# Softmax maxima laid into PSUM by four 32-row matmuls per batch, ahead of the scores

## What was changed

The pass with the row maxima leaves `scores`. A new function `shifts` opens each batch with four matmuls of 32 rows, one for each of two tiles and two heads, each into its own PSUM bank. For them the maxima stand four times in `row_max`, once in each block of 32 partitions, which takes a second reduce into `neg_max` on each group and four loads of the mask instead of two. In b = 7 VectorE spreads the maxima before it reduces the second half of the batch's scores, not after.

```diff
@@ -755,6 +755,7 @@
     LEAD = BATCHES + 1
     RING = 8
     HALF = KT // 2
+    ROWS = P // (2 * BATCH)
     PAIRS_B = PAIRS // B
 
     ADDS = (6, 7)
...
@@ -778,7 +779,7 @@
         rsum = m.sb("rsum", [P, CH])
         normed = [m.sb(f"normed{n}", [P, CH]) for n in range(2)]
         maxes = [m.sb(f"maxes{n}", [P, 2, CT, 4]) for n in range(2)]
-        neg_max = m.sb("neg_max", [P, 2, DH])
+        neg_max = m.sb("neg_max", [P, 2, BATCH, ROWS])
         row_max = [m.sb(f"row_max{n}", [P, CH], F32R) for n in range(2)]
         ident = m.sb("ident3", [P, P])
         mask_sb = m.sb("mask_sb", [P, CT, P])
...
@@ -874,8 +875,8 @@
             sp.dma_start(ident[:, :], identity).then_inc(consts_in, 16)
             sp.wait_ge(mask_clear, 1)
             sp.sem_inc(passed4, 1)
-            for u in range(2):
-                sp.dma_start(mask_sb[DH * u:DH * u + CT, :, :], row_mask.rearrange("m (t q) -> m t q", q=P)).then_inc(consts_in, 16)
+            for r in range(2 * BATCH):
+                sp.dma_start(mask_sb[ROWS * r:ROWS * r + CT, :, :], row_mask.rearrange("m (t q) -> m t q", q=P)).then_inc(consts_in, 16)
             for n in (1, 2, 3):
                 load_q(0, n)
             load_v(0, 0)
...
@@ -933,22 +934,26 @@
                                           start=True, stop=True)
                 mm.then_inc(a_done, 1)
 
+            def shifts(t, i, c):
+
+                need(pe, exp_done, BATCH * t)
+                if c % BATCHES == 0:
+                    pe.wait_ge(row_set, group(i, c) + 1)
+                for j in range(BATCH):
+                    for u in range(2):
+                        r = slice(ROWS * (2 * u + j), ROWS * (2 * u + j + 1))
+                        nc.tensor.matmul(s_bank[j][:, u, :], ones_row[r, :], row_max[c // BATCHES % 2][r, :], start=True, stop=False)
+
             def scores(t, i, c, j):
 
                 g8, tile = c // BATCHES, BATCH * (c % BATCHES) + j
                 w, q = g8 // QC, CH * (g8 % QC)
                 keys = slice(P * tile, P * (tile + 1))
-                need(pe, exp_done, BATCH * t + j - 1)
                 for k_part, q_part in ((0, 0), (1, 0), (0, 1)):
                     for u in range(2):
                         head = slice(DH * u, DH * (u + 1))
-                        nc.tensor.matmul(s_bank[j][:, u, :], k_hl[w][head, k_part, keys], q_hl[head, q_part, q:q + CH],
-                                         start=(k_part == 0 and q_part == 0), stop=False)
-                if tile == 0:
-                    pe.wait_ge(row_set, group(i, c) + 1)
-                for u in range(2):
-                    head = slice(DH * u, DH * (u + 1))
-                    mm = nc.tensor.matmul(s_bank[j][:, u, :], ones_row[head, :], row_max[g8 % 2][head, :], start=False, stop=True)
+                        mm = nc.tensor.matmul(s_bank[j][:, u, :], k_hl[w][head, k_part, keys], q_hl[head, q_part, q:q + CH],
+                                              start=False, stop=(q_part == 1))
                 mm.then_inc(s_done, 1)
 
             def values(t, i, c, j):
...
@@ -993,17 +998,19 @@
             def maxima_rows(g):
 
                 if isinstance(g, int) and g == -1:
-                    pe.wait_ge(consts_in, 48)
+                    pe.wait_ge(consts_in, 80)
                     pe.wait_ge(consts_set, 1)
                     pe.wait_ge(blank_set, 2)
                 pe.wait_ge(negmax_set, g + 2)
                 need(pe, acc_done3, 2 * g)
                 for u in range(2):
-                    mm = nc.tensor.matmul(m_bank[DH * u:DH * (u + 1), 0:P], neg_max[:, u, :], ident[:, :], start=True, stop=True)
+                    mm = nc.tensor.matmul(m_bank[DH * u:DH * (u + 1), 0:P], neg_max[:, u, :, :].rearrange("p j r -> p (j r)"), ident[:, :], start=True, stop=True)
                 mm.then_inc(row_done, 1)
 
             def batch(t, i, c):
                 g, g8, b = group(i, c), c // BATCHES, c % BATCHES
+                if within(t, TOTAL):
+                    shifts(t, i, c)
                 if within(t + LEAD, TOTAL):
                     maxima(i, c, 0)
                 if within(t, TOTAL):
...
@@ -1066,8 +1073,9 @@
                     g = group(i, c)
                     dve.wait_ge(max_done, KT * (g + 1))
                     need(dve, row_done, g)
-                    nc.vector.tensor_reduce(neg_max[:, :, 0:CT], maxes[g8 % 2][:, :, :, :], AX.X, ALU.max, negate=True
-                                            ).then_inc(negmax_set, 1)
+                    for copy in range(BATCH):
+                        ins = nc.vector.tensor_reduce(neg_max[:, :, copy, 0:CT], maxes[g8 % 2][:, :, :, :], AX.X, ALU.max, negate=True)
+                    ins.then_inc(negmax_set, 1)
 
             def mix_experts(g, i, g8):
 
...
@@ -1134,6 +1142,9 @@
                 g, g8, b = group(i, c), c // BATCHES, c % BATCHES
                 if within(t + LEAD, TOTAL):
                     maxima(i, c, 0)
+                if b == 7 and within(g + 1, GROUPS):
+                    spread_rows(g, g8)
+                if within(t + LEAD, TOTAL):
                     maxima(i, c, 1)
                 if b in (1, 5) and within(g, GROUPS):
                     sum_pairs(i, c)
...
@@ -1143,8 +1154,6 @@
                     normalise(g, g8)
                 if b in (4, 6) and within(g - 1, GROUPS):
                     add_output(g, i, g8, (4, 6).index(b))
-                if b == 7 and within(g + 1, GROUPS):
-                    spread_rows(g, g8)
                 if b == 7 and within(g, GROUPS):
                     mix_experts(g, i, g8)
 
```

More of the change, by code:

```diff
@@ L1052, in _ @@
         def _(dve):
-            nc.vector.memset(neg_max[:, :, :], 0.0).then_inc(blank_set, 1)
+            nc.vector.memset(neg_max[:, :, :, :], 0.0).then_inc(blank_set, 1)
             nc.vector.memset(ones_sum[:, :], 1.0).then_inc(blank_set, 1)
@@ L1126, in spread_rows @@
                 if isinstance(g, int) and g == -1:
-                    dve.wait_ge(consts_in, 48)
+                    dve.wait_ge(consts_in, 80)
                 dve.wait_ge(row_done, g + 2)
```

## What the kernel has to compute

```python
xn = _layernorm(x)
q = (h @ w_down_q.T) @ w_up_q.T      # b, 16 heads, 2048, 64, rotary after it
k = (h @ w_down_kv.T) @ w_up_k.T
scores = jnp.einsum('bhqd,bhkd->bhqk', q, k) * scale
attn = jax.nn.softmax(scores, axis=-1)
out = jnp.einsum('bhqk,bhkd->bhqd', attn, v)
out = out.transpose(0, 2, 1, 3).reshape(b, s, H * DH) @ w_out.T + residual
x = x + out + expert_mix(xn)          # top 2 of 16 experts
```

## The kernel as it stood

| what | before |
|---|---|
| timed executions, median | 3343.33 us |
| profiled execution | 3346.14 us |
| its span | 3344.3 us |
| TensorE matmul (PE) busy | 3127.9 us, 94% |
| VectorE (DVE) busy | 2347.7 us, 70% |
| ScalarE (ACT) busy | 1231.8 us, 37% |
| GpSimd (POOL) busy | 2191.2 us, 66% |
| PE share of the chain that ended last | 68% |
| mean granted TensorE clock | 0.969 |

### Its profile

How to read it: one execution, slowest core, us unless ns; L and a number is a source line. 1 busy time by engine, 2 the same in 40 slices (tenths; PEclk the granted TensorE clock), 3 DMA queues, 4 the chain that set the end, 5 groups by cost and what they waited for, 6 DMA issues and landing times.

```text
span 3344.3 us, 54338 instructions
## 1 busy us (share of the span) xinstructions
PE 3127.9 (94%) x17796; PEld 1597.1 (48%) x17797; DVE 2347.7 (70%) x2890; ACT 1231.8 (37%) x1476; POOL 2191.2 (66%) x1065
## 2 busy tenths in 40 slices
PE   7866899986999999999989998999899999999998
PEld 4422455553455555445545554555455545555553
DVE  6666777765777777767767776777677767777774
ACT  3311222221444444434434443444344434444443
POOL 2153000003888888878878887888788878888887
PEclk9988999997999999999999999999999999999999
DMA  7789544543010101111110101010101010101000
GB/s 258 281 285 295 192 164 170 176 163 153 17 57 17 56 17 56 34 40 40 40 56 18 54 18 56 18 56 23 51 23 58 17 57 17 56 17 56 31 29 21
DMA packets 134545, 271.12 MB, mean 81 GB/s; under 512 B 13929, under 2 KB 66153, under 8 KB 129778
## 3 DMA queue, kind: packets, MB, share of 16 engines
q1 hardware_dynamic: 121202, 223.44, 19.0%
q10 hardware_dynamic: 5760, 23.07, 2.3%
q0 software_dynamic: 7296, 20.98, 1.9%
HBM read 137.41 MB, written 125.83 MB: 79 GB/s over the span
## 4 chain that ended last, share of the span: by engine, by line
PE 68%; DVE 5%; issue 4%; ACT 0%; POOL 0%; DMA 0%; DVEq 0%; POOLq 0%; ACTq 0%; SPq 0%
PE o_bank L964 25%; PE s_bank L945 19%; PE a_bank L932 10%; PE s_bank L951 6%; PE m_bank L989 4%; DVE maxes L1063 3%; PE m_bank L973 2%; DVE normed L1112 2%; PE m_bank L1002 1%; ACT probs L1046 0%; POOL sums L1181 0%; DMA k_hl<-qk_scratch 0%; DVEq L1062 0%; DVE acc L1081 0%; POOLq L763 0%
## 5 line engine op out<-in xcount | busy, mean ns | idle before, releaser
L1063 DVE TENSOR_REDUCE maxes<-a_bank 128x2 f32<-128x1024 f32 x1024 | 1253.6, 1224 | 723.4 <-PE a_bank L932 716.4
L1181 POOL TENSOR_TENSOR sums<-sums,probs 128x1024 f32<-128x1024 f32 x640 | 1544.2, 2413 | 60.6
L1046 ACT ACTIVATE probs<-s_bank 128x1024 f32<-128x1024 f32 x1024 | 1000.3, 1025 | 1453.8 <-PE s_bank L951 1451.0
L964 PE MATMUL o_bank<-probs,v_sb 128*64 128x512 f32 x4096 | 995.6, 605 | 6.8 <-ACT probs L1046 1.8
L945 PE MATMUL s_bank<-q_hl,k_hl 64*128 64x512 f32 x6144 | 893.7, 394 | 23.2 <-issue 23.2
L945 PEld LDWEIGHTS s_bank<-q_hl,k_hl 64*128 64x128 f32 x6144 | 590.3, 186 | 139.2 <-issue 33.2
L932 PE MATMUL a_bank<-k_hl,q_hl 64*128 64x512 f32 x2048 | 476.7, 458 | 59.7 <-DVE maxes L1063 24.5
L1181 POOL TENSOR_TENSOR sums<-sums,pair_sum 128x1024 f32<-128x1024 f32 x128 | 306.7, 2396 | 295.4 <-DVE pair_sum L1092 295.4
L964 PEld LDWEIGHTS o_bank<-probs,v_sb 128*64 128x64 f32 x4096 | 248.2, 136 | 492.2 <-ACT probs L1046 304.0
L932 PEld LDWEIGHTS a_bank<-k_hl,q_hl 64*128 64x128 f32 x2048 | 197.4, 186 | 528.8 <-DVE maxes L1063 315.6
L951 PE MATMUL s_bank<-row_max,ones_row 64*128 64x512 f32 x2048 | 412.7, 392 | 0.0
(11 more groups left out here) (109 smaller groups left out, 1850.9 us busy)
## 6 DMA issues: line engine op xcount, KB each, us to landing
qk_scratch<-hi SPq DMA_DIRECT2D x128, 256.0 KB, 2.3
qk_scratch<-lo SPq DMA_DIRECT2D x128, 256.0 KB, 2.0
q_hl<-qk_scratch SPq DMA_DIRECT2D x64, 512.0 KB, 3.7
k_hl<-qk_scratch SPq DMA_DIRECT2D x16, 2048.0 KB, 8.0
v_scratch<-v_c SPq DMA_DIRECT2D x8, 2048.0 KB, 6.5
v_sb<-v_scratch SPq DMA_DIRECT2D x64, 256.0 KB, 8.0
slot_rows<-zeros ACTq DMA_DIRECT2D x8, 1280.0 KB, 9.4
rows<-slot_rows SPq DMA_DIRECT2D x80, 128.0 KB, 2.3
```

The lines of the kernel that those rows point to most:

```text
L964: mm = nc.tensor.matmul(o_bank[DH * u:DH * (u + 1), :], v_sb[w][:, u, tile, :], probs[:, 2 * ((BATCH * c + j) % RING) + u, :], start=(tile ...
L1046: nc.scalar.activation(probs[:, 2 * pair:2 * pair + 2, :], s_bank[j][:, :, :], ACT.Exp, scale=SCALE).then_inc(exp_done, 1)
L1063: nc.vector.tensor_reduce(maxes[g8 % 2][:, :, s // 4, s % 4:s % 4 + 1], a_bank[:, :, :], AX.X, ALU.max).then_inc(max_done, 1)
L1181: nc.gpsimd.tensor_tensor(total[:, :, :], probs[:, 0:2, :] if first else total[:, :, :], term, ALU.add).then_inc(add_done, 1)
```

## Forecast, written ahead of the run

Plain batches were taken as bound by the exponentials and those with extras by VectorE's reduce, so nearly none of TensorE's 113 us would show; 3343 plus 21 us for VectorE's new order gave 3364 us, range 3332 to 3410.

## On the chip

The edit cost 2.1% of the run time.

| | before | changed |
|---|---|---|
| median of four executions | 3344.11 us (3342.17 to 3349.86) | 3416.55 us (3412.72 to 3417.71) |
| span of the profiled execution | 3344.3 us | 3414.4 us |
| mean granted clock of TensorE | 0.969 | 0.971 |

The ratio is 1.0212, 95% interval 1.0194 to 1.0229. The clock is the same, so the 70 us between the spans are not the clock's.

The account below looks back on a forecast made before the run.

Parts of the forecast that it names:

- Two pairs fewer and one set more: Attention on TensorE: one set of four side by side replaces two pairs a batch, 0.22 us less, 113 us over 512 batches.
- five slots ahead of the first exponential: Head of each batch: shifts, maxima, three passes instead of maxima and four passes, so the exponentials stay where they are.
- Plain batches are set by the exponentials: Plain batches: exponentials run 1.95 us back to back, tile 1's values wait for the second; the batch's end stays put.
- In batches with extra matmuls the saving turns into a wait for VectorE's reduce: Batches with extras: second maxima move ahead only some 0.1 us, shifts put 0.22 us in front; no gain.
- VectorE's new order makes it idle for about 0.4 us: Once a group, spreading waits for transposed maxima; b = 0's second maxima come about 0.3 us later, 64 x 0.33 is 21 us.
- The sum: Whole kernel: 3343 + 21, about 3364 us; slower by over 0.3% given chance 0.58.

## Afterwards

### Why the prediction missed

**The main cause of the measured outcome** is the time that the four 32-row matmuls hold TensorE ahead of the first exponential: 0.44 us from their first weight load to the next one's, where the one pair of 64-row matmuls that stood ahead of it before takes 0.22. They do run side by side; a second set of four in the same batch added only 0.22 us. The other 0.2 us is the step back to 64-row matmuls: their weight load waits 0.25 us, where a load of the same form runs under the matmuls ahead of it. (Half of the 0.2 us falls on the set, which takes 0.44 us where a pair that opens a batch takes 0.34, and half on the maxima behind it, 0.33 and not 0.22.) With the set put between 64-row matmuls, so that there were two such steps ahead of the exponentials, it took 0.43 and 0.44 us to the next load, the exponentials began 0.2 us later again, and the kernel took 3488.46 us. The Trainium skill, "TensorEngine Tiling (Array Packing)", section "Key Properties", says that a change of tiling mode drains TensorE; this case's traces agree, and the step costs some 0.2 us here, at the full clock.

**Each plain batch is late by that.** (A group is a pair of heads and 512 queries in eight batches, b = 0 to 7, of two key tiles each; b = 2, 4, 6 and 7 have extra matmuls, the others are plain, and b = 4 also follows VectorE's normalising.) The exponentials began 1.67 us into a plain batch and not 1.46, and the values that end the batch wait for the second exponential. Plain batches went from 4.49 to 4.67 us, a group of eight batches from 38.65 to 39.74, and 64 groups make 70 us of the 72 that were measured (3344.11 to 3416.55 us). With both tiles' maxima ahead of the batch as ordinary 64-row pairs, and no 32-row matmul at all, the kernel took 3432.22 us: the set of four is worth two pairs in time. With only one pair ahead, a group took 38.69 us, against 38.64 before the change.

Point by point:

- *Two pairs fewer and one set more, the set taken as one slot, the 0.22 us of one pair of 64-row matmuls.* This is the step that failed. The prediction counted five slots ahead of the first exponential, before and after. Side by side was right, one slot was not: the set and the step behind it took 0.44 us. The missing term is 0.2 us in each batch but those that wait for VectorE anyway (b = 4, which got 0.16 us shorter).
- *Plain batches are set by the exponentials, so TensorE's saved work does not show in them.* Right. With VectorE's reduce cut from 1.23 to 0.69 us, and no wait for it left, a plain batch still took 4.67 us.
- *In batches with extra matmuls the saving turns into a wait for VectorE's reduce, which lets the second maxima move ahead by some 0.1 us, while the set puts 0.22 us in front.* Right in kind. The second maxima came 1.82 us behind the first, where they had come 1.96, after a wait of 0.37 us. But 0.22 less 0.1 is 0.12 us that the sum put at nothing for these batches, and with 0.44 us in front the second maxima came 0.30 us later from the head of the batch; b = 2 and 6 grew by 0.19 and 0.15 us. With the reduce cut to half of its columns the batches b = 2, 4 and 6 gave back 0.20 to 0.24 us each, and the kernel took 3366.66 us.
- *VectorE's new order makes it idle for about 0.4 us, all behind it slides by that, and this costs 0.33 us a group, 21 us in all.* The slide came, the cost did not. With that order and one 64-row pair ahead, b = 7 and b = 0 together took 9.14 us, against 9.10 before. There the mixing of experts began 2.23 us behind the transposing's first load in the median, and not 1.86, so 0.37 us later; but it ran 717 ns where it had taken 1100, and VectorE was through with it 2.94 us behind that load, against 2.96 before. In the changed kernel it ran 596 ns. So the slide was made good by a shorter instruction, which nobody forecast; what it would have cost without that, no run shows.
- *The sum.* 3364 us held 21 us that did not come and lacked some 70 us that did. That the direction was right is luck: the one cost that the sum counted bore 3 us at most.

### What to carry to other kernels

Packing small matmuls side by side has a price at its borders: count the step to the next form of matmul, and put a packed set where the form changes anyway or make it long enough to pay. Between the values (128 rows) and the maxima (64 rows) the set brought one step more than before; between two 64-row passes it brought two, and plain batches took 4.87 us and not 4.67. In these traces a set of four 32-row matmuls saved one slot of 0.22 us against two pairs and paid 0.2 us for the step. Count, too, what stands ahead of the first result that another engine waits for, and not only the sum of an engine's work: there a slot moved ahead costs its whole length, and a slot saved behind it may be worth nothing.

### What the runs showed that was not expected

- TensorE stops at each return of the loop over the groups: twice, for 4.60 and 5.27 us, in the kernel before, and once, for 4.64 us, with one pair moved ahead; the changed kernel has both stops too. The granted clock fell to 0.50 (the lower level, 1.2 GHz) about the end of the first stop, for 10 us in four of the five returns of the kernel before and for 3 us in four of the five with the pair moved. The stop that is gone there was worth 28 us, more than a third of what the change cost. The Trainium skill, "Runtime: NRT & Kernel Launch", section "Instruction fetch mechanics", says that a taken branch outside of the current window forces a fetch of its target. The traces of these three kernels fit that: at every one of the five returns a 16 KB DMA packet of the kind `instruction` ends 1.3 to 1.8 us before TensorE goes on, at either stop, and in the kernel before TensorE runs 10 recorded loads and matmuls between the stops each time. With the pair moved the second packet comes as late, but TensorE has work until then and does not stop. The DMA engines are as busy with one stop (share 0.98, 395 GB/s) as with two (0.97, 386 GB/s), so their load alone does not make the second. Why moving one pair took it away was not tried; that it moved the edge between two blocks of instructions is a guess.
- One instruction of VectorE, the mixing of experts (`scalar_tensor_tensor`, 128x256), took 1100 ns in the median before, 717 with one pair ahead, 596 in the changed kernel and 1347 with the halved reduce, on the same operands, with GpSimd busy beside it. Its cause was not tried either.
